# Weighing the expert results on ScalarE and VectorE instead of GpSimd

### What is the reference?

```python
def body(acc, params):
    Wgu, bgu, Wd, bd, w_e = params
    ...
    return (acc + out * w_e[:, None], None)
...
x = _from_tokens(t, x)                      # t + the weighed results of two experts
x = x + _L1_conv_ref(_ln_c(x), ...)         # layer norm, four 1x1 convolutions, their taps, attention
```

### Which lines change?

GpSimd's `weigh` is gone. The first expert's result is scaled by ScalarE, seven instructions for each group, for group g+2 in its step g; the first group's is weighed by VectorE as before. The second expert's result is multiplied and added by VectorE in seven combined instructions, in place of one addition.

```diff
-            def weigh(g, u, k_th):
-                first = isinstance(g, int) and g == 0
-                if first:
-                    po.wait_ge(s_y_first[1], 16)
-                else:
-                    po.wait_ge(s_y[u], 32 * (k_th - 1 + u))
-                po.sem_inc(tick, 1)
-                for k in range(1 if first else 0, 2):
-                    y = by_pixel(YK[u][k])
-                    ins = po.tensor_tensor(y, y, wk[k][:, ds(g * ROW, ROW)].unsqueeze(2).to_broadcast((P, ROW, C)), ALU.mult)
-                ins.then_inc(s_yw, 1)
...
-            def conv_step(g, u, k_th):
-                if there(g + 2):
-                    weigh(g + 2, u, k_th + 1)
-                over_norm(g, u, k_th)
-
-            po.wait_ge(R[0]["expd"], 2)
-            weigh(0, 0, 1)
-            weigh(1, 1, 1)
-            over_groups_ahead(po, conv_step)
+            over_groups_ahead(po, over_norm)
...
+            def weigh_first(g, u, k_th):
+                act.wait_ge(s_y[u], 32 * (k_th - 1 + u))
+                act.sem_inc(tick, 1)
+                for n in range(ROW):
+                    y = YK[u][0][:, n * C:(n + 1) * C]
+                    ins = act.activation(y, y, ACT.Copy, scale=wk[0][:, ds(g * ROW + n, 1)])
+                ins.then_inc(s_yw, 1)
+
             def out_of_turn(g):
...
                     ins = act.activation(pairs[k][64:P, ds(at, P)], ps[2 + k][64:P, 0:P], ACT.Relu, scale=BN_SCALE)
                 ins.then_inc(c_y12, 1)
+                if there(g + 2):
+                    weigh_first(g + 2, u, k_th + 1)
                 if there(g + 1):
                     out_of_turn(g + 1)
...
+            act.wait_ge(R[0]["expd"], 2)
+            weigh_first(1, 1, 1)
             deviations(0)
...
-            def add_results(g, u):
+            def add_weighted(g, u, k):
+                for n in range(ROW):
+                    x_n = pixel(X, g, n)
+                    ins = v.scalar_tensor_tensor(x_n, YK[u][k][:, n * C:(n + 1) * C], wk[k][:, ds(g * ROW + n, 1)],
+                                                 x_n, ALU.mult, ALU.add)
+                return ins
+
+            def add_results(g, u, k_th):
                 q = Chain(ve, c_f, 2 * g)
                 if isinstance(g, int) and g == 0:
                     ve.wait_ge(R[0]["expd"], 2)
                     ve.wait_ge(s_y_first[0], 16)
-                    for n in range(ROW):
-                        ins = v.scalar_tensor_tensor(pixel(X, 0, n), YK[u][0][:, n * C:(n + 1) * C], wk[0][:, n:n + 1],
-                                                     pixel(X, 0, n), ALU.mult, ALU.add)
-                    q.order(ins)
-                    ve.wait_ge(s_yw, 1)
+                    q.order(add_weighted(0, 0, 0))
+                    ve.wait_ge(s_y_first[1], 16)
                 else:
-                    ve.wait_ge(s_yw, g + 1)
+                    ve.wait_ge(s_yw, g)
+                    ve.wait_ge(s_y[u], 32 * (k_th - 1 + u))
                     q.order(v.tensor_tensor(group(X, g), group(X, g), YK[u][0], ALU.add))
-                v.tensor_tensor(group(X, g), group(X, g), YK[u][1], ALU.add).then_inc(c_add, 1)
+                ve.sem_inc(tick, 1)
+                add_weighted(g, u, 1).then_inc(c_add, 1)
...
-                    add_results(g + 1, 1 - u)
+                    add_results(g + 1, 1 - u, k_th + u)
...
-            add_results(0, 0)
+            add_results(0, 0, 1)
```

### What did one profiled run look like?

How to read it: one execution, slowest core, us unless ns; L and a number is a source line. 1 busy time by engine, 2 the same in 40 slices (tenths; PEclk the granted TensorE clock), 3 DMA queues, 4 the chain that set the end, 5 groups by cost and what they waited for, 6 DMA issues and landing times.

```text
span 814.4 us, 18591 instructions
## 1 busy us (share of the span) xinstructions
PE 620.6 (76%) x4431; PEld 529.5 (65%) x4432; DVE 469.4 (58%) x1677; ACT 440.1 (54%) x1590; POOL 388.1 (48%) x530
## 2 busy tenths in 40 slices
PE   2888950029999999528799992999999840999993
PEld 1666650029999999513344541889899740999993
DVE  4578754007777778599911445367765553455562
ACT  2556551019999999505452332577865430676662
POOL 4047777747888888675400000000434354466663
PEclk9755555559999999858899996699988865899997
DMA  6701112113333333265410115531332243333330
GB/s 231 232 29 54 56 56 73 59 51 92 91 93 88 89 91 88 89 199 181 159 45 1 45 46 156 170 96 55 129 104 93 76 169 121 107 104 107 100 94 9
DMA packets 71805, 79.94 MB, mean 98 GB/s; under 512 B 11844, under 2 KB 57800, under 8 KB 71492
## 3 DMA queue, kind: packets, MB, share of 16 engines
q1 hardware_dynamic: 61044, 55.95, 23.2%
q0 software_dynamic: 10704, 23.33, 8.5%
HBM read 43.36 MB, written 36.34 MB: 98 GB/s over the span
## 4 chain that ended last, share of the span: by engine, by line
PE 32%; DVE 9%; issue 5%; ACT 5%; DMA 3%; POOL 2%; SPq 1%; POOLq 0%; DVEq 0%; ACTq 0%
PE ps L1232 6%; PE ps L1070 5%; PE ps L1086 5%; ACT gram_dn L905 4%; PE ps L1157 2%; PE ps L1213 2%; PE ps L1259 2%; PE ps L1159 2%; PE ps L1191 1%; PE ps L1192 1%; POOL out L631 1%; DVE H L1594 1%; PE ps L1164 1%; DMA attention_xf<-HT_A 1%; DVE X L1574 1%
## 5 line engine op out<-in xcount | busy, mean ns | idle before, releaser
L1070 PE MATMUL ps<-xT,uT 128*128 128x128 f32 x1288 | 174.6, 279 | 0.4
L1070 PEld LDWEIGHTS ps<-xT,uT 128*128 128x128 f32 x1288 | 159.7, 195 | 3.2 <-issue 2.9
L627 POOL DMA_INDIRECT expert_results<-O,dest x105 | 107.2, 1021 | 32.0 <-issue 27.1
L1062 PE MATMUL ps<-ident,XB 128*128 128x128 f32 x161 | 45.1, 280 | 70.3 <-DMA XB<-expert_slots 70.3
L601 POOL DMA_INDIRECT expert_slots<-pads,pos x12 | 12.3, 1026 | 169.3 <-DVE pos L1411 166.2
L1513 DVE SCALAR_TENSOR_TENSOR hid<-ps,uT,gate 128x128 f32<-128x128 f32 x210 | 63.8, 345 | 49.8 <-ACT gate L774 48.9
L757 ACT ACTIVATE xT<-ps 128x128 f32<-128x128 f32 x161 | 45.6, 283 | 75.5 <-PE ps L1062 64.0
L905 ACT ACTIVATE gram_dn<-ps 128x128 f32<-128x128 f32 x256 | 66.5, 313 | 30.9 <-PE ps L1217 30.9
L780 ACT ACTIVATE hid<-ps,uT 128x128 f32<-128x128 f32 x224 | 64.0, 369 | 34.1 <-PE ps L1070 34.1
L590 POOL DMA_INDIRECT expert_slots<-travel,pos x56 | 54.2, 968 | 52.2 <-DVE pos L1411 35.5
L631 POOL DMA_INDIRECT out<-O,dest x56 | 56.0, 1000 | 42.6 <-POOL dest L612 29.4
(11 more groups left out here) (275 smaller groups left out, 1314.5 us busy)
## 6 DMA issues: line engine op xcount, KB each, us to landing
XB<-expert_slots SPq DMA_DIRECT2D x56, 130.0 KB
XB<-expert_slots SPq DMA_DIRECT2D x105, 66.0 KB
travel<-expert_results SPq DMA_DIRECT2D x14, 448.0 KB, 4.4
tokens<-X SPq DMA_DIRECT2D x7, 448.0 KB, 5.4
travel<-attention_x SPq DMA_DIRECT2D x32, 98.0 KB
travel<-attention_xf SPq DMA_DIRECT2D x32, 98.0 KB
gu_y<-in_wtab SPq DMA_DIRECT2D x1, 3088.0 KB, 16.5
X<-in_x SPq DMA_DIRECT2D x1, 2688.0 KB, 9.0
```

Source lines behind the costliest of these rows:

```text
L627: po.indirect_dma_start(out=results, out_offset=bass.IndirectOffsetOnAxis(ap=dest[u][:, 0:1], axis=0), in_=O[u % OUT_SLOTS][:, :], in_offs ...
L1062: nc.tensor.transpose(ps[u % 2][:, 0:BLK], XB[u][:, 0:C], ident[:, :]).then_inc(s["T"], 1)
L1070: ins = mm(ps[2 + u % 4][:, c * BLK:(c + 1) * BLK], WB[u % W_SLOTS][:, c * P:(c + 1) * P], xT[u % 2][:, :], start=True, stop=True)
```

### How fast was the old version?

| what | value |
|---|---|
| time, median of 3 runs | 814.47 us (812.04 to 816.84) |
| time of the profiled execution | 816.18 us |
| its span | 814.4 us |
| results of group 0 start to load | 342.17 us |
| first multiplication of the taps (L1157) | 422.88 us |
| PE, DVE, ACT, POOL busy | 76%, 58%, 54%, 48% of the span |
| one addition of 128x896 on VectorE (L1574, L1575) | 1.06 to 2.46 us |
| one multiplication of 128x896 on GpSimd (L658), x13 | mean 2.04 us |

### What happened to the run time?

Change in run time: +5.2%.

| | before | changed |
|---|---|---|
| time, median | 815.46 us (812.04 to 816.84, 4 runs) | 857.06 us (856.64 to 858.22, 4 runs) |
| ratio to before | | 1.0521, 95% interval 1.0498 to 1.0544 |
| span of the profiled execution | 814.4 us | 854.3 us |
| results of group 0 start to load | 342.17 us | 340.59 us |
| first multiplication of the taps | 422.88 us | 460.96 us |

The change costs 41.6 us. From the first load to the taps the stage took 80.7 us before and 120.4 after, 39.7 us more, which is nearly the whole difference of the spans, 39.9.

What follows compares the result with a forecast made beforehand. The prediction took a closed ring through ScalarE, VectorE and TensorE as the bound: 7.7 plus 10.5 us make a turn of 18, five turns start the taps at 469 instead of 422.9, 46 us later; 860 us, range 845 to 876.

Steps and rivals of the forecast that it cites:

- The number of turns: In the stage before the taps, five weighings, those of groups 2 to 6, were to make five turns.
- the ring: Scaling of group g+2 waits behind pairs of group g, which VectorE's order makes pairs of g+1 need; 18 us a turn.
- The length of a turn: One round through ScalarE, VectorE and TensorE: 7.7 us to the normalization's end plus 10.5 to the pairs' end, 18 us.
- The prices within it: Scalings 2.0 us on ScalarE; on VectorE addition 1.1, multiply-adds 2.2, normalization 1.9; reciprocal and gaps 0.5; together 7.7.
- the leg from the end of the normalization to the end of the pairs: Taken as 10.5 us a turn, from 12.3 for group 0 and 9.1 for group 1 in the trace before.
- TensorE's clock in that leg: TensorE, idle some 8 us per turn, should be slow often; a turn of 20 us with the slow clock.
- 16 us or a little less: The length of one turn if TensorE kept its fast clock throughout.
- The ends of the stage: Pairs of group 0 end near 370 us, those of group 5 near 460, taps start some 9 us later, at 469.
- The total: Time of the whole changed kernel: 860 us, range 845 to 876; chance 0.95 of slower by over 0.5%.
- The gain that the change was credited with: Without GpSimd, VectorE's slowed additions (2.40 us instead of 1.09) end and group 0's normalization falls from 4.29 to about 1.9.
- The way to the other side: If ScalarE weighed ahead without being held by the pairs, VectorE's period would fall from 9.2 to about 8.3 us: 808 us.

### Why was the prediction right, and where its sizes were off?

**The cause.** The kernel became 5.2% slower (815.46 to 857.06 us) because ScalarE's scaling of group g+2 was put behind its writes of the pairs of group g, the results of that group's convolutions for which the next stage, the taps, waits. VectorE adds group g+2 before it normalizes group g+1, and the pairs of group g+1 need that normalization. So the scaling, VectorE's two additions, the normalization, TensorE's turning (its transposes) and convolutions, and ScalarE's writes of the pairs follow one another without overlap, once for each group. The prediction said this, and the trace shows it: VectorE waited five times for the scaling, 47.1 us in all, where no such wait had been, while no engine was busy for half of the stage (at most 56.7 of 125 us, TensorE).

Runs show it too. With nothing but the scaling moved up within ScalarE's step, ahead of its writes of y34 (the group's first convolutions) and of the pairs, the kernel took 832.79 us, 24.3 less. With the scaling done one group further ahead instead, same work on the same engines, it took 818.75 us, so 38.3 of the 41.6 us hang on the order of the work. (ScalarE's seven steps were written out there instead of looped. No run separates that, but a loop is not what VectorE had waited for: in the changed kernel the scaling started 0.02 us after the pairs ended.) With only the first expert's results scaled by ScalarE, and the second's still weighed by GpSimd, it took 854.98 us; with only the second expert's multiplied and added by VectorE, and the first's still weighed by GpSimd, 814.98 us, the time of before. With seven copies, 1.50 us, put behind ScalarE's scaling of each group it took 866.46 us, 9.4 more.

In ScalarE's order the scaling at 368.15 us started only when the pairs had ended at 368.13, though the loads of its data had been issued by 349.16 and took some 4.6 us to land. The Trainium skill, page PSUM — Partial Sum Buffer, section Engine vs sequencer instructions, says that the queues of ScalarE, VectorE and GpSimd are strictly first in, first out; the trace agrees.

**The number of turns, right.** The prediction counted five weighings in the ring, groups 2 to 6. There were five waits.

**The length of a turn, 18 us predicted, 17.05 measured.** The pairs of group 0 ended at 368.13 us and those of group 5 at 453.37, 85.2 us for five turns. From the end of the pairs to the end of the next normalization 7.7 us were predicted, and 7.9 to 8.0 measured in four turns, 7.6 in the last. The prices within it held: the scaling 2.15 us (2.0), the additions 1.09 and 1.93 (1.1 and 2.2), the normalization 1.88 (1.9), reciprocal and gaps 0.5 to 0.9 (0.5). The term that was mis-sized is the leg from the end of the normalization to the end of the pairs: 10.5 us predicted, 9.2 measured in each of the five turns (376.11 to 385.33, for one). The prediction took its 10.5 from between two legs of the kernel before, 12.3 us for group 0 and 9.1 for group 1. That 9.2 lies next to the 9.1 is chance: before, TensorE turned group 1 at the full clock but only 0.85 us after its normalization, and ScalarE took it up only behind the pairs of group 0; now TensorE starts at once, at the low clock.

**TensorE's clock in that leg.** The prediction let it run low for a good part of the leg, since TensorE would idle some 8 us a turn. It idled 9.4 to 9.8 us before the turning of each of groups 1 to 5, and the clock did fall: the first convolution step of a group, four matrix multiplications, took 3.36 us at the low clock (1.2 GHz) in group 0 and 1.67 at the full one (2.4 GHz) in groups 1 to 5. But in each turn the low clock met only the turning (1.76 us instead of 0.98) and part of the last convolution step of the group before, which stands next in TensorE's order (2.46 instead of 1.67); by the convolutions of the group itself it was full again. So the slow clock was worth about 1.6 us a turn (an estimate, the sum of the two differences), and without it a turn would have been some 15.5 us, the "16 us or a little less" of the prediction. The Trainium skill, page TensorE: Matmul & The Clock Gate, section Part 1, says that the gate knows two states, half rate when idle and full rate when busy; the trace agrees, with 3.36 and 1.67 us for the same four instructions.

This price is not fixed. With seven copies more on ScalarE for each group, TensorE idled 10.9 to 11.4 us a turn and the five turns grew by 2.5 us beyond the copies themselves; with plain additions in place of the multiply-adds the way from the pairs to the next normalization was 1.1 us shorter, but the leg grew to between 9.6 and 10.2 us, and the five turns together were only 1.4 us shorter.

**The ends of the stage.** The pairs of group 0 were predicted at 370 us and ended at 368.13. From the pairs of group 5 to the taps 9 us were predicted and 7.6 measured. Together with the five turns (4.8 us) that puts the taps 8 us earlier than the predicted 469.

**The total, 860 us predicted, 857.06 measured.** That the total came nearer than its parts is partly luck. The taps came 8.0 us earlier than predicted, the total only 2.9. The rest was covered by what the sum did not hold: 1.8 us more behind the start of the taps (393.3 against 391.5), 1.7 us by which the medians differ by more than the two spans do, 1.0 us by which the median of the kernel before rose with a fourth run (814.47 to 815.46), and about 0.5 of rounding. The cause of the 1.8 us is open. It is not the ring: the profiled executions of all five further kernels had 393.1 to 394.1 us there, the one that took the time of before too.

**The gain that the change was credited with, right and kept, but small beside the ring.** Without GpSimd's multiplications the normalization of group 0 fell from 4.29 to 1.88 us and an addition from 2.40 to 1.09. Group 0's pairs ended 4.3 us earlier, 1.6 of them because the loads had started earlier. As the first turn of the ring starts from these pairs, the 4.3 us count in full: from the pairs of group 0 to those of group 5 it took 42.9 us before (372.38 to 415.28) and 85.2 after, 42.3 more, and the taps came 38.1 later.

**The way to the other side, wrong.** The prediction said that, with the scaling not held by the pairs, VectorE would pace with 8.3 us a group and the time be 808 us. Neither place tried gave this. Ahead of ScalarE's writes of y34 and the pairs the scaling stood in a second, shorter ring of 13.5 us a turn, and the time was 832.79 us. One group further ahead the ring no longer set the pace, but the scaling stood between ScalarE's pairs and its next evacuation, which TensorE needs at once: 10.2 us a group, 818.75 us. The step that failed is an assumption that the prediction left unsaid, that ScalarE, busy for 4.75 of 9 us in the kernel before (389 to 398 us), has room for 2 us anywhere in its order.

### What carries over to other kernels?

When work moves to another engine, follow that engine's order and ask of each thing that stands ahead of the new instruction whether it needs, over the other engines' orders, the result of the new instruction one round earlier; if so a pipeline has become a ring, and its turn is the sum of all its parts, however idle each engine is. Such a ring shows itself by engines that are busy in turn and one wait that repeats once a round; it is opened by doing the moved work one round further ahead, which spreads a turn over two rounds, and proved by adding a known time to one link and finding it again times the number of rounds. The sizes need not match exactly: here 1.53 us in each of five turns, 7.7 us, came back as 10.2 us of the stage, since a longer turn also let TensorE's clock stay low for longer. Moving it a few instructions up in the same round may only find a shorter ring, as it did here.

### What did the runs show of the hardware?

VectorE's instructions with two operands in SBUF, and its normalizations of 128x128, grow when GpSimd multiplies in SBUF at the same time: 1.09 to 2.40 us for one addition of 128x896, 1.93 to 3.02 for seven multiply-adds, 1.88 to 4.29 for seven normalizations of 128x128. The moments did not: seven of them took 1.45 us beside GpSimd and without it. The Trainium skill, page SBUF — State Buffer, section Who interferes with whom, says that VectorE and GpSimd share one pair of ports and that an instruction of VectorE with two inputs in SBUF contends with a reading GpSimd; by that rule the trace agrees for the additions and the multiply-adds.

A scale read from SBUF makes ScalarE's instruction longer: seven scalings of 128x128 took 2.15 us, seven plain copies of the same tiles 1.50, a difference of 93 ns for each. The Trainium skill, page ScalarE: Activation LUTs, section What ACT_TABLE_LOAD costs, gives about 93 ns for each operand of this kind, and the trace agrees.
